# Fused early-fusion block: slots of the second value addition, the last query couple, the normed tiles and the second moments in the attention stage

### What does this kernel compute?

```python
N, HEADS, R = 324, 12, 64           # 196 patch tokens + 128 text tokens, DIM 192
x      = layernorm(h)                                    # per token over 192 features
latent = x @ basis_w.T                                   # [N, R]
mats   = core / HEADS + (head_residual - mean(head_residual, 0))   # [HEADS, R, R]
query  = latent @ mats[head]                             # [HEADS, N, R]
probs  = softmax(query @ latent.T / 8)                   # [HEADS, N, N]
v      = x @ value_w.T + value_b                         # per head 16 features
h      = h + concat(probs @ v)
# then: layernorm(h), router logits, top 2 of 8 experts, experts, weighted sum added to h
```

### Which lines change?

The second value addition (tiles 0 and 1 of the keys) goes on VectorE from the front of head 7 to head 6, behind that head's maximum. The last couple of queries is made in head 8 instead of head 9, on TensorE, ScalarE and VectorE alike, since all three read `COUPLE_SLOT`. The three normed tiles of the first layernorm go from heads 6, 7 and 8 to heads 7, 8 and 8, and the moments of the second layernorm from head 7 to head 8, behind the first maximum there. No instruction is added or removed.

```diff
--- before.py
+++ after.py
@@ -525,7 +525,7 @@
 PICK_STEPS = {3: range(0, 2), 4: range(2, 7), 5: range(7, 11), 6: range(11, 15)}
 
 STATS_SLOT = {1: (0, 1), 2: (2,)}
-NORM_SLOT = {6: 0, 7: 1, 8: 2}
+NORM_SLOT = {7: (0,), 8: (1, 2)}
 POST_STATS_SLOT = {5: (0,), 6: (1, 2)}
 POST_NORM_SLOT = {10: (0,), 11: (1, 2)}
 
@@ -554,7 +554,7 @@
 LAST_PAIRS = [14, 15]
 
 COUPLES = HEADS // 2
-COUPLE_SLOT = {0: 0, 1: 1, 3: 2, 5: 3, 7: 4, 9: 5}
+COUPLE_SLOT = {0: 0, 1: 1, 3: 2, 5: 3, 7: 4, 8: 5}
 PAIR_COUPLE = [(h - 1) // 2 for h in PAIR_HEAD]
 HALVES = [(0, BANK), (BANK, 3 * N)]
 
@@ -1349,8 +1349,6 @@
                         scale_products(i - 1, 1 - p, 1 + h // 3)
                     if prep and h == LATENTS_AT + 1:
                         latents(i + 2, p, ps_m[:, 1, :])
-                    if front and h == 7:
-                        value(i + 1, 1 - p, 1)
                     if post and h == 0:
                         maximum(i, p, LAST_PAIRS[0])
                         maximum(i, p, LAST_PAIRS[1])
@@ -1362,6 +1360,8 @@
                         maximum(i + 1, 1 - p, PAIRS_BEFORE[h])
                     if prep and h in STATS_SLOT:
                         layernorm_stats(i + 2, p, STATS_SLOT[h])
+                    if post and h == 8:
+                        post_moments(i - 1)
                     if h == 8:
                         sums_inverse(i, 0)
                     for n in picking[:len(picking) // 2]:
@@ -1370,6 +1370,8 @@
                         value(i + 1, 1 - p, 0)
                     if front and h in PAIRS_AFTER:
                         maximum(i + 1, 1 - p, PAIRS_AFTER[h])
+                    if front and h == 6:
+                        value(i + 1, 1 - p, 1)
                     if prep and h in (4, 5):
                         layernorm_refine(i + 2, 2 * (h - 4) + 1)
                     if prep and h == 2:
@@ -1380,10 +1382,9 @@
                         picks_step(i - 2, n)
                     if post and h in POST_STATS_SLOT:
                         post_stats(i - 1, 1 - p, POST_STATS_SLOT[h])
-                    if post and h == 7:
-                        post_moments(i - 1)
                     if prep and h in NORM_SLOT:
-                        layernorm(i + 2, p, NORM_SLOT[h])
+                        for t in NORM_SLOT[h]:
+                            layernorm(i + 2, p, t)
                     for n in picking[-1:]:
                         picks_step(i - 2, n)
                     if post and h in (9, 10):
```

### Where does the old version spend its time?

The page is one execution under the profiler, slowest core; times in us unless marked ns, Lnnn a source line. Parts: engine busy times, 40 slices in busy tenths (PEclk is TensorE's granted clock), DMA queues, the critical chain, the costliest instruction groups (busy, mean ns, idle before and its releaser), DMA issues. The chain is left out here.

```text
span 1296.3 us, 26622 instructions
## 1 busy us (share of the span) xinstructions
PE 1009.4 (78%) x7372; PEld 842.5 (65%) x7373; DVE 776.8 (60%) x2088; ACT 576.9 (45%) x1177; POOL 353.4 (27%) x657
## 2 busy tenths in 40 slices
PE   1659884587998999999999999518999999999300
PEld 1659883366777777777777777306888887888200
DVE  3569996454666767677777665326444544445355
ACT  0057871144555556556555655315444444444100
POOL 2112212000033223333333333651222222222322
PEclk9978996588999999999999999757999999999655
DMA  8460002335344334444444432124211111111287
GB/s 190 90 161 19 19 22 61 77 74 163 97 117 105 97 97 107 116 110 108 110 116 106 112 94 74 34 70 130 59 56 56 52 55 57 52 53 40 58 232 206
DMA packets 117863, 118.26 MB, mean 91 GB/s; under 512 B 19263, under 2 KB 108660, under 8 KB 117808
## 3 DMA queue, kind: packets, MB, share of 16 engines
q1 hardware_dynamic: 98956, 90.90, 27.6%
q0 software_dynamic: 11008, 20.76, 5.3%
q10 hardware_dynamic: 7844, 5.92, 1.8%
HBM read 49.53 MB, written 28.51 MB: 60 GB/s over the span
## 5 line engine op out<-in xcount | busy, mean ns | idle before, releaser
L1197 DVE TENSOR_REDUCE row_max<-ps_s 128x2 f32<-128x648 f32 x248 | 201.1, 811 | 132.2 <-PE ps_s L1473 130.4
L1035 ACT ACTIVATE probs<-ps_t 108x512 f32<-108x512 f32 (+1 forms) x384 | 201.0, 574 | 57.1 <-PE ps_t L1499 52.2
L1498 PE MATMUL ps_t<-q_lo,lat_one 128*108 128x324 f32 (+2 forms) x768 | 200.1, 298 | 3.3 <-DMA q_lo<-max_rows 1.9
L1499 PE MATMUL ps_t<-q_hi,lat_t 128*108 128x324 f32 (+2 forms) x768 | 189.2, 288 | 0.0
L1473 PE MATMUL ps_s<-lat_q,q_hi 128*128 128x324 f32 x481 | 132.6, 355 | 38.2 <-DMA q_hi<-q_couple 36.7
L1808 POOL DMA_INDIRECT results<-result,goal_int x88 | 86.5, 983 | 247.6 <-DVE result L1949 220.7
L1498 PEld LDWEIGHTS ps_t<-q_lo,lat_one 128*108 128x108 f32 x768 | 135.6, 177 | 7.8 <-issue 4.1
L1499 PEld LDWEIGHTS ps_t<-q_hi,lat_t 128*108 128x108 f32 x768 | 135.9, 177 | 1.5 <-issue 0.2
L1473 PEld LDWEIGHTS ps_s<-lat_q,q_hi 128*128 128x128 f32 x481 | 80.6, 195 | 78.0 <-DVE row_max L1197 26.3
L952 POOL TENSOR_TENSOR h_back<-h_back,scaled 128x192 f32<-128x192 f32 x48 | 28.7, 598 | 361.5 <-DVE scaled L1214 242.1
L2042 PE MATMUL ps_y<-w_both,hT_hi 128*128 x352 | 114.3, 381 | 5.8 <-issue 3.5
(11 more groups left out here) (267 smaller groups left out, 2246.3 us busy)
## 6 DMA issues: line engine op xcount, KB each, us to landing
q_hi<-q_couple SPq DMA_DIRECT2D x384, 81.0 KB
lines<-in_x SPq DMA_DIRECT2D x8, 1176.0 KB
rows<-rows_by_expert SPq DMA_DIRECT2D x88, 96.5 KB, 1.9
q_lo<-q_lo SPq DMA_DIRECT2D x96, 81.0 KB
part<-results SPq DMA_DIRECT2D x32, 147.0 KB
w_raw<-in_L_ffn_w SPq DMA_DIRECT2D x1, 3072.0 KB, 14.0
w_raw<-in_L_ffn_w SPq DMA_DIRECT2D x2, 1536.0 KB, 13.5
part<-results SPq DMA_DIRECT2D x16, 192.0 KB
```

The lines of the kernel that those rows point to most:

```text
L1035: act.activation(probs[:, slot, a:b], ps_t[0:KEYS, a:b], ACT.Exp, scale=SCORE_SCALE).then_inc(probs_ready, 1)
L1197: dve.tensor_reduce(row_max[:, p, 2 * j:2 * j + chunks], src[:, :].rearrange("p (c m) -> p c m", c=2)[:, 0:chunks, 0:N], AX, ALU.max).then ...
L1498: pe.matmul(ps_t[0:KEYS, a:b], lat_one[:, p, keys], q_lo[:, p, queries], start=True, stop=False)
L1499: mm = pe.matmul(ps_t[0:KEYS, a:b], lat_t[:, p, keys], q_hi[:, p, queries], start=False, stop=True)
```

### How fast was the old version?

| what | value |
|---|---|
| time, median of 3 runs | 1298.1 us (1294.11 to 1301.84) |
| profiled execution, its own time | 1298.03 us |
| span of its trace | 1296.3 us |
| mean granted TensorE clock | 0.899 |
| TensorE busy | 1009.4 us (78%) |
| VectorE busy | 776.8 us (60%) |
| ScalarE busy | 576.9 us (45%) |
| GpSimd busy | 353.4 us (27%) |

### What was expected?

TensorE was taken as nearly continuous in the attention stage, with two waits per image where the change acts. Gains of 0.4 + 0.5 = 0.9 us, 15 times, took 1298 to 1285 us, range 1279 to 1292 us.

### Did it help?

Run time went down by 0.88%.

The changed kernel takes 1283.8 us (median of 8 runs, 1281.5 to 1289.5) against 1294.6 us for the kernel before in the 8 runs taken beside it (1293.5 to 1301.8): a ratio of 0.9912, 95% interval 0.989 to 0.9934, so 10.8 us or 0.9% faster. The profiled execution has a span of 1281.6 us at a mean granted clock of 0.905. TensorE is busy 1008.8 us and VectorE 781.6 us, both within 0.7% of before: what changed is mostly waiting, not work.

The account below looks back on a forecast made before the run.

Parts of the forecast that it names:

- its sum of 15 times 0.9 us: Attention stage: 0.4 + 0.5 = 0.9 us won per image, in 15 images that prepare a successor, 13.5 us in all.
- The head 7 step: Head 7: the transposes' 1.10 us wait for the second value addition goes, except for 0.1 us; about 1.0 us won.
- The step at the transposes of head 9: Head 9: two normed tiles add about 0.28 us; transposes begin about 1.7 us behind the maximum's start; 0.4 us gain left.
- The head 10 step: Head 10, thirteenth pair: 0.5 us of the 1.34 us wait for copies goes; the rest becomes a wait for VectorE.
- The rival: Head 8: VectorE waits for ScalarE's copy of couple 5, each image loses 0.3 us, 1303 us; slower by over 0.5%: 0.05.

### Why the prediction came true, and which of its steps did not

The prediction was right in direction and size (1285 us forecast, 1283.8 us measured, 13.5 us forecast as gain and 10.8 us measured), but its sum of 15 times 0.9 us is not how the time was won. That the time itself came within 1.2 us is in part luck: the forecast started from 1298 us, and the kernel before measured 1294.6 us in the runs beside the changed kernel, 3.4 us less, while the gain was 2.7 us less than forecast.

**Main cause.** The second value addition no longer holds up TensorE in head 7. With that part alone in the kernel before, the time fell by 13.1 us (1282.0 against 1295.2 us, ratio 0.9898) and one image of the steady stage from 34.60 to 33.82 us. The other parts of the change add nothing to that in the steady stage, where they cost 0.36 us: with all of it an image takes 34.18 us and the kernel wins 10.8 us.

**The head 7 step was right.** It said that the 1.10 us wait would go except for about 0.1 us. In the changed kernel the transposed products follow the pair of scores without a gap, where TensorE stood idle for 1.10 us before. This wait was not the same in all 15 images, though: in the trace of before it was 1.10 us in twelve, and 0.40, 0.28 and 0.82 us in the first two and the last.

**The step at the transposes of head 9 was mis-sized, and this is the term that failed.** It said that a second normed tile behind the scaled products would make them begin 1.7 us behind the start of the maximum ahead of them instead of 1.44 us, so that 0.4 us of the gain would be left. They begin 2.00 us behind it, and the distance from the pair of scores made in head 7 to the transposes, 7.44 us before, is 7.42 us: 0.02 us is left, not 0.4 us. The forecast also said that TensorE would wait about 0.55 us there, and the profile shows 0.55 us; that agreement is luck, since the distance from the pair of scores of head 9 to the transposes grew from 0.37 us (613.42 to 613.79) to 1.12 us (603.62 to 604.74), by 0.75 us. The expected part is the tile itself, 0.28 us. The missed part is another 0.28 us: the second tile runs against GpSimd's addition to `h_back`, which the scaled products release, takes up to 0.65 us instead of 0.37 us and ends 0.12 us after that addition. With the scaled products put behind both tiles no tile was longer than 0.38 us. In the kernel before nothing was lost in this place, because the remainder of the last couple stood there (at 613.65, beside the addition at 613.59), and it took 0.49 us as in other places; with that remainder moved to head 8 the second tile came to stand there. The Trainium skill states the rule in "SBUF — State Buffer", section "Who interferes with whom": a `tensor_scalar` can run in a mode that takes the port pair shared with GpSimd, and "Whoever issues first gets the shared pair for the whole instruction; the other **fully blocks**". By that rule, the trace agrees: the tile issued while GpSimd's instruction ran ended just behind it, and the first tile, already under way when that instruction was released, kept its 0.37 us. The trace does not show the other order: the addition, released while the first tile still ran, took 0.59 us, as it did with no tile beside it.

The rest of that miss is 0.1 us: the maximum in question came 0.58 us earlier against the pair of head 7 (6.00 to 5.42 us), where 0.4 and 0.28, that is 0.68 us, are needed for the forecast. The query of the last couple writes the same `ps_q` as couple 4, so it waits until VectorE has taken couple 4's remainder. That ended at 598.54 (598.05 + 0.49) and the query began at 598.60, 0.24 us behind the start of the last routing products. With the couple alone moved, VectorE was done with it early, and the query began 0.08 us behind them (602.94 to 603.02). These 0.16 us, too short for the profile to show as a wait, were not in the forecast.

**The head 10 step was right.** It said that of the 1.34 us wait for the copies 0.5 us would go and the rest would become a wait for VectorE. The distance from the transposes to the thirteenth pair fell by 0.43 us (3.38 to 2.95 us), and 0.93 us of wait for a maximum is left. With the couple alone moved it fell by the same 0.43 us; but that kernel began its transposes 0.32 us later (7.76 against 7.44 us behind the pair of head 7), since the query stands ahead of the maxima of head 8 and gives nothing back in head 9, where VectorE's chain and not TensorE sets the start.

**What the sum left out.** The sum gave each image the same gain. In the traces the second stretch of the stage fell by 3.2 us (40.95 to 37.78 us). There the 3 MB load of expert weights stands in the sync queue right behind the copies of the last couple; the next load behind it took 7.26 us to issue, and TensorE waited 6.67 us for the first couple of the next image. With the last couple made a head earlier, the load starts earlier and that wait was 3.77 us, both in the changed kernel and with the couple alone moved. With the load issued two images later, the long stretch went with it (second stretch 32.9 us, fourth 46.2 us), so the load is its cause. What the earlier couple wins there is not a fixed sum: with the value addition moved too, but the tiles and moments at their old places, the wait was 4.46 us and the second stretch 39.42 us. Moving the couple alone won 6.3 us (1288.9 us, ratio 0.9956) although a steady image fell by 0.08 us only; 3.2 us of it lie in that one stretch and about 1 us in the steady ones. In the pair of traces another 1.8 us lie in the seventh stretch, where the kernel before ran at a clock of 0.95; why it did, and whether its other runs did, stays open.

**So the total agreed by two errors of opposite sign:** 0.43 us instead of 0.9 us in a steady image (6.0 us over 14 stretches instead of 12.6 us), and on the other side 2.8 us more than that in the second stretch, which the sum did not hold. Another 0.9 us came in image 14, behind these stretches, as the sum had it. Of the 10.8 us about 1 us is assigned to nothing by this. The parts of the change also do not add up: with the value addition and the couple moved, but the normed tiles and moments at their old places, the kernel took 1281.4 us (ratio 0.9894) and a steady image 33.91 us, hardly other than the value addition alone with 33.82 us. Moving the tiles and moments costs 0.26 us per image: it saves 0.29 us in head 7, where a tile no longer stands before the last routing step, and loses 0.56 us before the transposes.

**The rival did not come in.** It had VectorE wait in head 8 for ScalarE's copy of the last couple and hold up the maxima and tiles. In the changed kernel VectorE takes that remainder at 599.67, right behind a normed tile, and then waits 0.30 us for the scores instead. With the couple alone moved VectorE did wait 0.50 us for the copy, but the maximum behind it still had to wait 0.31 us for the scores, so nothing was lost by it.

### What carries over to other kernels?

When two waits of one in-order engine are removed, first ask which chain sets the next meeting point behind them: here the gain of the first had to pass the chain maximum, scaled products, normed tiles, transposes, and work put on that chain cost its full length, while work taken off TensorE beside it won nothing. Count as part of such a chain what it sets free on another engine: here the second VectorE instruction behind the one that released a GpSimd addition took 0.65 us instead of 0.37 us. And look at the unsteady images too, since a large load queued behind the moved transfers can make one image worth as much as seven others (3.2 us against 0.43 us here).

### What did the runs show of the hardware that was not expected?

- A VectorE `tensor_scalar` of 128x192 f32 from SBUF took 0.37 us, and up to 0.653 us while a GpSimd addition of the same size (0.59 us) ran. In the kernels with the couple alone or value addition and couple moved, the tiny VectorE product of 128x3 that then stands in that place took 0.55 us instead of 0.15 us:

```profile
608.16 0.37 DVE L1171 TENSOR_SCALAR xn<-h_front,moments,newton 128x192 f32<-128x192 f32 x1
608.45 0.55 DVE L1149 TENSOR_TENSOR newton<-rstd 128x3 f32<-128x3 f32 x1
```

  This is from the kernel with the couple alone. It cost nothing there, because the maximum behind it was not the last thing that TensorE waited for.
- The issue of the `h_front` load right behind the 3 MB load on the same sync queue took 6.9 to 7.8 us in all seven traces, where the same issue took 0.3 to 0.6 us in the other images of the kernel before.
- The stretch in which TensorE had stood idle for 6.5 to 6.7 us in one piece had a granted clock of 0.92 (before) and 0.85 (load two images later); with 3.8 us it was 0.95, with 4.5 us (value addition and couple moved) 0.91, and 1.00 in the steady stretches. TensorE was busy 37.4 us with 272 matmuls in the stretch at 0.85, and 32.2 us with 274 in a steady one of before, so more was lost there than the wait itself. The order is not strict, and the wait is not the only thing that can go with a lower clock: the seventh stretch of before had 0.95 with no wait over 1.66 us in it.
